# Stacked keys written by TensorE from repeated weights, maxima from the stacked operands, and queries two groups ahead

### What does this kernel compute?

```python
# x (4, 1024, 256), ctx (4, 77, 256), 16 heads of 16
def xattn(q_in, ctx):
    q, k, v = heads(q_in @ Wq + bq), heads(ctx @ Wk + bk), heads(ctx @ Wv + bv)
    attn = softmax(einsum('bhqd,bhkd->bhqk', q, k) / 4)
    return merge(einsum('bhqk,bhkd->bhqd', attn, v)) @ Wo + bo

x = x + tanh(g_xattn[0]) * L0_xattn(layernorm(x), ctx)   # biases of q, k, v are zero
x = x + tanh(g_ffn[0])   * L0_ffn(layernorm(x))          # int8 activations, ternary weights
x = x + tanh(g_xattn[1]) * L1_xattn(layernorm(x), ctx)
x = x + tanh(g_ffn[1])   * L1_moe(layernorm(x))          # top 2 of 8 experts
```

### What does the change do?

The key weights are laid out on the host so that each pair of heads appears three times (keys_w), and eight products on TensorE give the stacked keys' 96 rows at once. ScalarE evacuates them with the bias kbias as fp16, VectorE forms the low third, and VectorE writes them to KS with a mask by row in place of the 36 DMA copies. KB and KT are gone. The maxima are computed from qS and KS without their last two rows: for each of four pairs one matmul of 128 columns and one of 26. All eight groups are unrolled; transposes of x and queries of group i + 2 are worked on in slots 5 to 8 of group i, where before those of group i + 1 were in slots 0 and 1 of group i. The output path moves from slots 5, 7 and 8 to slots 1, 2 and 4, and shares the banks WF with the queries; the maxima have the banks WT. In the preparation, raw values and their selection move behind the first queries and between the first maxima.

```diff
-SLOTS = {
-    "pe": {"xh": 0, "xl": 0, "q0": 1, "q1": 1, "max": (5, 6, 7, 8, 9, 10, 11, 12), "mt": 14, "ch": 10, "cl": 11, "p0": 14, "p1": 16},
-    "act": {"x": 0, "q0": 2, "q1": 2, "c": 6, "mt": 7},
-    "dve": {"x": 1, "q0": 3, "q1": 3, "max": (3, 3, 3, 4, 4, 5, 5, 6), "stats": 1, "attend": 4, "c": 6, "out": 9, "norm": 6},
-    "pool": {"c": 4, "rsqrt": 4, "bias": 5, "x": 7, "lo": (0, 1, 2, 3, 5, 7, 9)},
-}
-
-
-def build(nc, x, ctxT, g_att, g_ffn, attn_w, attn_bcol, attn_brow, fw1, fb1, fw2, fb2,
+LO_POOL = (0, 2, 3, 5, 6, 7, 9)
+MAX_AT = {True: (4, 4, 5, 5, 6, 6, 7, 7), False: (2, 2, 3, 3, 4, 5, 5, 6)}
...
-                sp.dma_start(wraw[:, 1:3], w[:, 1:3]).then_inc(sem("kv_in"), 16)
+                sp.dma_start(kraw, keys_w[l].rearrange("(c p) n -> p c n", p=P)).then_inc(sem("kv_in"), 16)
+                sp.dma_start(wraw[:, 1], w[:, 1]).then_inc(sem("kv_in"), 16)
...
-            def stack_keys(l):
-
-                sp.wait_ge(sem("klo_ready"), KC * (l + 1))
-                sp.wait_ge(sem("ks_zero"), l + 1)
+            def max_rows(l):
...
-                stack = KS[l].rearrange("p (u g) b n -> p u (g b) n", u=NPR)
-                keys = KT.rearrange("p a g (b k) -> p a (g b) k", b=B)
-                for c0, k0, n, h in ((0, 0, NK, 0), (NK, 0, CUT, 1), (None, CUT, REM, 1)):
-                    for u in range(NPR):
-                        c = P + u * REM if c0 is None else c0
-                        for j, a in enumerate((0, 0, 1)):
-                            r0 = (2 * j + h) * HD
-                            sp.dma_start(stack[r0:r0 + HD, u, :, c:c + n], keys[(2 * u + h) * HD:(2 * u + h + 1) * HD, a, :, k0:k0 + n]
-                                         ).then_inc(sem("ks_in"), 16)
...
+            def keys(l):
                 if l:
                     pe.wait_ge(sem("ffn_out"), NT)
                 pe.wait_ge(sem("kv_in"), 16 * KV_DMAS * (l + 1))
-                for m in range(KC):
+                for q in range(NP_):
                     for c in range(KC):
-                        last = T.matmul(ps[:, m, 0:B * NK], wraw[:, 1, c, m * P:(m + 1) * P], cxt[:, c, :],
+                        last = T.matmul(ps[0:KR - 2, q, 0:B * NK], kraw[:, c, q * (KR - 2):(q + 1) * (KR - 2)], cxt[:, c, :],
                                         start=c == 0, stop=c == KC - 1)
                     last.then_inc(sem("kt_ps"), 1)
...
-                def max_scores(n, other=False):
-
-                    base_ = WT if other and n % 2 else WF
-
-                    def run():
-                        t, g = n // KC, n % KC
-                        if n == 0:
-                            pe.wait_ge(sem("qhi_ready"), KC * (gi + 1))
-                            pe.wait_ge(sem("qlo_ready"), KC * (gi + 1))
-                        else:
-                            after(pe, "max_done", GT * KC * gi + n - (1 if other else 0))
-                        for h in range(2):
-                            last = T.matmul(ps[:, base_ + h, 0:4 * NK], qT[:, 0, g, t * P:(t + 1) * P],
-                                            KB[:, b, g, h * 4 * NK:(h + 1) * 4 * NK], start=True, stop=True)
-                        last.then_inc(sem("max_ps"), 1)
-                    return run
...
+            def max_scores(l, i, n, other=False):
+
+                gi, b, t, g = i + NG * l, i // 2, n // KC, n % KC
+                bank = WF if other and n % 2 else WT
+                if n == 0:
+                    pe.wait_ge(sem("qs_in"), 16 * QS_DMAS * (gi + 1))
+                else:
+                    after(pe, "max_done", GT * KC * gi + n - (1 if other else 0))
+                for u in range(NPR):
+                    q, c0 = KC * u + g, (u % 2) * 2 * NK
+                    rows = qS[l][i % 2][0:KR - 2, q, t * P:(t + 1) * P]
+                    T.matmul(ps[:, bank + u // 2, c0:c0 + P], rows, KS[l][0:KR - 2, q, b, 0:P], start=True, stop=True)
+                    last = T.matmul(ps[:, bank + u // 2, c0 + P:c0 + 2 * NK], rows, KS[l][0:KR - 2, q, b, P + u * REM:P + (u + 1) * REM],
+                                    start=True, stop=True)
+                last.then_inc(sem("max_ps"), 1)
...
+            def group(l, i):
+                first, back, nxt, ahead = i == 0, i > 0, i + 1 < NG, i + 2 < NG
                 for n in range(NSLOT):
                     if n + 2 < NSLOT:
-                        scores(l, i, b, par, n + 2)
-                    for job in before.get(n, ()):
-                        job()
-                    values(l, i, b, par, n)
-                    for job in behind.get(n, ()):
-                        job()
-                    if n + 2 >= NSLOT and nxt is not None:
-                        scores(l, i + 1, nxt, 1 - par, n + 2 - NSLOT)
-
-            def slots(front, back):
-                before, behind = {}, {}
-
-                def put(place, job):
-                    (behind if place % 2 else before).setdefault(place // 2, []).append(job)
-                at = SLOTS["pe"]
-                if front:
-                    xh, xl, q0, q1, mxs, mt = front
-                    put(at["xh"], xh)
-                    put(at["xl"], xl)
-                    put(at["q0"], q0)
-                    put(at["q1"], q1)
-                    for n, job in enumerate(mxs):
-                        put(at["max"][n], job)
-                    put(at["mt"], mt)
-                if back:
-                    for name, job in zip(("ch", "cl", "p0", "p1"), back):
-                        put(at[name], job)
-                return before, behind
-
-            def batch(l, b, first=False, last=False):
-                before, behind = slots(query_jobs(l, 2 * b + 1, b, 1), None if first else out_jobs(l, 2 * b - 1))
-                if first and l == 0:
-                    behind.setdefault(5, []).append(weight_sums)
-                half(l, 2 * b, b, 0, before, behind, b)
-                front = None if last else query_jobs(l, 2 * b + 2, b + 1, 0)
-                half(l, 2 * b + 1, b, 1, *slots(front, out_jobs(l, 2 * b)), None if last else b + 1)
+                        scores(l, i, n + 2)
+                    if first and n < 2:
+                        (lambda: x_t(l, 1, 0), lambda: query(l, 1, 0))[n]()
+                    if back and n == 1:
+                        ctx_t(l, i - 1, 0)
+                    if back and n == 2:
+                        ctx_t(l, i - 1, 1)
+                    for k in range(GT * KC):
+                        if nxt and MAX_AT[first][k] == n and (k == 0 or MAX_AT[first][k - 1] != n):
+                            max_scores(l, i + 1, k)
+                    if l == 0 and first and n == 4:
+                        weight_sums()
+                    if back and n == 4:
+                        project_out(l, i - 1, 0)
+                    if nxt and n == (8 if first else 7):
+                        max_t(l, i + 1)
+                    values(l, i, n)
+                    for k in range(GT * KC):
+                        if nxt and MAX_AT[first][k] == n and k and MAX_AT[first][k - 1] == n:
+                            max_scores(l, i + 1, k)
+                    if first and n < 2:
+                        (lambda: x_t(l, 1, 1), lambda: query(l, 1, 1))[n]()
+                    if back and n == 4:
+                        project_out(l, i - 1, 1)
+                    if ahead and n in (5, 6):
+                        x_t(l, i + 2, n - 5)
+                    if ahead and n in (7, 8):
+                        query(l, i + 2, n - 7)
+                    if n + 2 >= NSLOT and nxt:
+                        scores(l, i + 1, n + 2 - NSLOT)
...
+                keys(l)
                 pe.wait_ge(sem("c_in"), 80)
+                x_t(l, 0, 0)
+                x_t(l, 0, 1)
+                pe.wait_ge(sem("wsplit"), 2 * l + 1)
+                query(l, 0, 0)
+                query(l, 0, 1)
+                raw_values(l)
+                pe.wait_ge(sem("ks_ready"), l + 1)
+                for n in range(GT * KC):
+                    max_scores(l, 0, n, other=True)
+                    if n % 2:
+                        select_values(l, n // 2)
+                max_t(l, 0)
+                pe.wait_ge(sem("ks_in"), 16 * (l + 1))
+                scores(l, 0, 0)
+                scores(l, 0, 1)
+                pe.wait_ge(sem("vm_ready"), B * (l + 1))
+                pe.wait_ge(sem("vr_ready"), B * (l + 1))
                 pe.wait_ge(sem("wsplit"), 2 * (l + 1))
+                for i in range(NG):
+                    group(l, i)
...
+            def keys_lo(l, q):
+                dve.wait_ge(sem("khi_ready"), KC * NPR * l + q + 1)
+                ins = V_.scalar_tensor_tensor(KH[64:KR - 2, q, :], ps[64:KR - 2, q, 0:B * NK], kb3[64:KR - 2, q:q + 1],
+                                              KH[64:KR - 2, q, :], ALU.add, ALU.subtract)
+                ins.then_inc(sem("klo_ready"), 1)
+
+            def stack_keys(l):
+                dve.wait_ge(sem("klo_ready"), KC * NPR * (l + 1))
```

(121 more changed lines are left out.)

377 lines of the change are left out of this document (166 added, 211 removed).

### What did one profiled run look like?

One profiled execution on the slowest core, in us unless ns is written; L12 is line 12 of the kernel. 1 busy time (PEld: TensorE's weight loads), 2 busy tenths in 40 slices (PEclk: granted clock), 3 DMA queues, 4 the chain that ended last, 5 costly groups with the idle time before them and its releaser, 6 DMA issues.

```text
span 1331.6 us, 29208 instructions
## 1 busy us (share of the span) xinstructions
PE 984.0 (74%) x8867; PEld 727.4 (55%) x8868; DVE 919.1 (69%) x2067; ACT 573.1 (43%) x995; POOL 628.6 (47%) x486
## 2 busy tenths in 40 slices
PE   6267877755566656478878723369999999999996
PEld 2134544432333333245545523258888888888885
DVE  4568777775888876467877579846666666666664
ACT  1234465434867894345555446213232323232321
POOL 2134566653545543356575546223444444545444
PEclk7666798866757688668898655569999999999998
DMA  2611111104111100211111058222223223322231
GB/s 80 195 34 25 26 33 40 25 1 130 48 32 48 47 17 13 43 33 27 26 46 27 1 186 275 65 65 37 42 42 48 46 43 48 48 48 45 44 47 17
DMA packets 69254, 71.30 MB, mean 54 GB/s; under 512 B 24582, under 2 KB 57736, under 8 KB 69064
## 3 DMA queue, kind: packets, MB, share of 16 engines
q1 hardware_dynamic: 48652, 42.68, 11.5%
q0 software_dynamic: 15168, 19.50, 9.2%
q10 hardware_dynamic: 5376, 8.39, 1.8%
HBM read 39.82 MB, written 18.74 MB: 44 GB/s over the span
## 4 chain that ended last, share of the span: by engine, by line
PE 49%; DVE 22%; issue 8%; ACT 6%; SPq 6%; POOL 5%; DMA 2%; DVEq 0%; POOLq 0%; ACTq 0%
PE ps L775 16%; PE ps L789 15%; DVE WE L1119 4%; PE ps L485 4%; SPq L341 3%; PE ps L559 3%; PE ps L441 2%; DVE WE L1166 2%; PE ps L540 2%; PE ps L763 1%; ACT WE L912 1%; SPq L352 1%; PE ps L537 1%; PE ps L519 1%; DVE area L1381 1%
## 5 line engine op out<-in xcount | busy, mean ns | idle before, releaser
L1000 ACT ACTIVATE X<-ps,b1t 128x256 f32<-128x256 f32 x312 | 130.7, 470 | 329.3 <-PE ps L775 329.3
L1730 POOL DMA_INDIRECT out<-area x78 | 128.8, 1652 | 207.1 <-DMA out<-area 117.8
L775 PE MATMUL ps<-area,WE 128*128 128x256 f16 x1872 | 215.1, 275 | 5.5 <-DVE area L1493 3.4
L789 PE MATMUL ps<-WE,X 128*128 x1872 | 210.6, 273 | 0.0
L1636 POOL TENSOR_TENSOR WE<-WE 128x512 f16<-128x512 f32 (+1 forms) x112 | 135.1, 1213 | 156.1 <-ACT WE L855 156.1
L775 PEld LDWEIGHTS ps<-area,WE 128*128 x1872 | 183.0, 99 | 34.4 <-issue 10.9
L789 PEld LDWEIGHTS ps<-WE,X 128*128 128x128 f16 x1872 | 181.6, 98 | 20.3
L852 ACT ACTIVATE WE<-ps 128x512 f16<-128x512 f32 (+1 forms) x160 | 95.7, 598 | 104.2 <-PE ps L537 98.7
L1119 DVE TENSOR_REDUCE WE<-ps 128x8 bf16<-128x616 f32 x128 | 101.3, 797 | 49.6 <-PE ps L485 49.1
L559 PEld LDWEIGHTS ps<-WE 128*128 128x128 f16 (+1 forms) x1920 | 76.0, 103 | 71.7 <-DVE WE L1166 35.1
L559 PE MATMUL ps<-WE 128*128 128x34 f16 (+3 forms) x1920 | 85.9, 190 | 39.5 <-DVE WE L1166 27.6
(11 more groups left out here) (228 smaller groups left out, 1887.9 us busy)
## 6 DMA issues: line engine op xcount, KB each, us to landing
WE<-WE SPq DMA_DIRECT2D x144, 64.0 KB, 2.0
area<-ew SPq DMA_DIRECT2D x16, 512.0 KB, 3.5
area<-ew ACTq DMA_DIRECT2D x16, 512.0 KB, 5.4
rows<-area SPq DMA_DIRECT2D x8, 512.0 KB, 3.1
out<-X SPq DMA_DIRECT2D x8, 512.0 KB, 6.1
X<-x SPq DMA_DIRECT2D x3, 1024.0 KB, 8.6
area<-WE SPq DMA_DIRECT2D x48, 64.0 KB, 2.0
area<-fw SPq DMA_DIRECT2D x2, 1024.0 KB, 11.6
```

The source lines that it names most:

```text
L775: last = T.matmul(ps[:, H1 + q, (m % 2) * ST:(m % 2 + 1) * ST], lw, xsT[:, par, w, c, :], start=n == 0, stop=n == 5)
L789: last = T.matmul(ps[:, YB2[s_], 0:D], hid[:, par, w, m * ST + s_ * P:m * ST + (s_ + 1) * P], rw, start=n == 0, stop=n == 3 * MC - 1)
L1000: last = A.activation(gel[:, q, v * ST:(v + 1) * ST], ps[:, 1 + q, v * ST:(v + 1) * ST], ACT.Gelu, bias=b1t[:, bass.ds(e * MC + 2 * q + v, ...
L1730: G.indirect_dma_start(out, bass.IndirectOffsetOnAxis(ap=scatter_now[:, par, s_:s_ + 1], axis=0), yb[:, par, s_, :], None, bounds_check=B ...
```

### What were the times without the change?

| | us |
|---|---|
| median of three runs | 1334.89 |
| lowest, highest | 1331.79, 1337.16 |
| time of the profiled execution | 1333.48 |
| its span | 1331.6 |
| busy TensorE matmul | 984.0 |
| busy VectorE | 919.1 |
| busy ScalarE | 573.1 |
| busy GpSimd | 628.6 |

### What was predicted before the run?

The prediction saw little room on TensorE (busy 79 of 100 us) and VectorE (78) in the groups. It took 17 us off for the preparations and 6 for sixteen groups: 1335 - 17 - 6 = 1312 us, range 1284 to 1340.

### Did it help?

The edit cost 8.3% of the run time.

The changed kernel took 1442.33 us (median of four runs, 1441.89 to 1454.9) against 1334.66 us: a ratio of 1.083, 95% interval 1.0768 to 1.0893. It is slower by 108 us.

The account below looks back on a forecast made before the run.

Parts of the forecast that it names:

- The preparation: Before each layer's groups: dropping 36 of 37 key copies gives back 10 us in the first layer, 7 in the second.
- The eight short matmuls of a maximum: In the groups: estimated at 0.65 us, 0.2 us more for each maximum, 1.6 us a group.
- the rival of a 0.8 us maximum between two reductions: In the groups: each gains 3 us of waiting and loses none, +48 - 17, or 1366 us; slower given 0.16.
- Queries two groups ahead: In the groups: removes most of TensorE's idle time before values and scores, about 2 us a group.
- net -0.4 us a group, -6 us in sixteen: In the groups: about 2 us less waiting from earlier queries against 1.6 us for the maxima's short matmuls.
- neither has much room: In the groups: TensorE is busy 79 of 100 us and VectorE 78, so both have little room.

### Why was the prediction wrong?

Main cause: the change moves the output path of each group (transposes of the attention output, its projection, its addition to X) from slots 5 to 9 into slots 1 to 5, and that move alone is enough to make the kernel slow. Put by itself into the kernel before, with keys, maxima and queries untouched, it took 1448.7 us against 1336.1 us, a ratio of 1.084 (1.081 to 1.087); the whole change took 1442.3 us and 1.083. The other way round, the changed kernel with the old order of its groups, the new keys and maxima and a third buffer for the stacked queries took 1354.9 us, and that kernel with only the output path put back at its new places 1474.9 us.

How it costs. A group runs in four stretches, here as the mean of eight middle groups, four in each layer, in us:

| from | to | before | output path alone moved | whole change |
|---|---|---|---|---|
| maxima turned | next group's first score | 5.0 | 5.1 | 4.8 |
| first score | first maximum | 8.7 | 12.7 | 11.6 |
| first maximum | last maximum | 11.1 | 14.1 | 16.8 |
| last maximum | maxima turned | 1.5 | 4.4 | 2.7 |
| the group | | 26.2 | 36.3 | 35.9 |
| of it TensorE busy | | 21.2 | 25.6 | 24.1 |

Before, the 24 matmuls of the projection (2.9 us at full clock) stood in the first stretch, where the scores of the next group have to wait anyway for the maxima to be copied and to land by DMA. At one such place it took 4.75 us with the projection in it and 5.19 us with the projection taken away: the work was free there. At its new place it stands in the run of eight maxima, where TensorE and VectorE take turns (matmuls, reduction, matmuls), and that stretch grew by 3.0 us. The stretches ahead of it and behind it grew by 4.0 and 2.9 us, since the other parts of the path stand there now. TensorE waits 1.9 us for ScalarE, whose copy of the context transposes now comes ahead of the first maximum, and 1.5 us for VectorE behind the last, where the addition to X now comes ahead of a subtraction that the values need. Meanwhile the first stretch, at the place read, has TensorE busy 2.4 of 6 us, at half clock, against 3.6 of 4 us at full clock before.

In the whole change the queries move too. Those of the group after next fill the first stretch, 4.75 us at full clock, and in their old place, between the first score and the first maximum, TensorE stands for 4.5 us instead. So the idle gap of the output path's move alone is not there, and the loss shows in the other stretches; no run moved the queries by themselves.

How much of it is the clock can be bounded only. With the output path alone moved, the groups took 525 us in place of 413. TensorE was busy 370 us in place of 316 with the same matmuls, at a mean granted clock of 0.69 in place of 0.80, and idle 156 us in place of 97. So some 53 us of the 113 are the same matmuls taking longer, which the lower clock accounts for, and 59 us are longer waits. For the whole change it is 52 us and 87 us of the 139. No run held the clock while the order changed, so how many of the waits the slower matmuls caused is not shown. In the run with the output path moved the clock fell to 0.50 at 202 us, behind 4 us in which TensorE was busy 1.85 us, stayed there through the gap and was back near 1.00 at 212 us. The Trainium skill, "TensorE: Matmul & The Clock Gate", section "HAM oscillation — how this bites in real kernels", tells of gaps that return with every piece of work and let the engine fall back to half its clock each time. The trace agrees in kind: 0.50 where the gap lies, and 1.00 at the same place before.

Point by point:

- The preparation, forecast to gain 17 us by dropping 36 key copies. Right in kind, and too small: the first score came 18 us earlier (70.2 to 52.0 us), and the stretch between the layers was 10 us shorter, 28 us in all.
- The eight short matmuls of a maximum, forecast at 0.65 us in place of 0.45. They took 0.48 us at full clock: the moving columns are 616 in both. Issued twice, they cost 0.44 us more for each maximum. The forecast's 1.6 us a group was 0.2 us, and the rival of a 0.8 us maximum between two reductions did not come either. What the stacked maxima did cost is elsewhere: in the first group of each layer the first one waits 5.0 us for the stacked queries, in first groups that are 35 us longer together. The forecast saw this wait in the preparation only.
- Queries two groups ahead, forecast to remove 2 us of waiting a group. That was read too high: of the 9.1 us of idle time before values and scores in 4.2 groups, only the 3.7 us that a DMA ended could go, 0.9 us a group; the values waited for VectorE and GpSimd. The wait for a DMA at the first score did go, but waits of another kind came: 4.1 us a group before the values (1.4 before), 1.3 us for the addition into banks that both paths now share. Moving that addition ahead of two reductions gained 8.5 and 11 us of the 108, in one run each.
- The step that failed is "net -0.4 us a group, -6 us in sixteen". It priced only what the change adds to and takes from a group, and took the places of the rest as neutral; the move of the output path was in the diff and in no term of the sum, and it alone cost 113 us. The busy share of 79 in 100 was read as "neither has much room", where the question was which stretches of the group have room and which don't. The groups grew by 139 us where 6 us less was forecast. The range's upper end, 1340 us, and the one rival priced, 1366 us, were passed by the 1442 us measured, since neither held a term for the move.

What was believed on the way and fell: the longest wait of the changed kernel, 4.5 us before the values of slot 1, came from the normalisation, which took 4.7 us beside two of GpSimd's subtractions in place of 2.1 us. With the normalisation on ScalarE the wait was gone and the kernel gained 9 us: TensorE waited longer for ScalarE and for the stacked queries instead, and its granted clock fell from 0.75 to 0.68.

What stays open: the old order with the new operands kept 465 us of groups against 413, at a granted clock of 0.69. Of these 52 us, 35 lie in the two first groups, which still had the changed order and took 42.1 and 41.4 us, and TensorE's busy time is 40 of the 52. How much of the first groups is the wait for the stacked queries, and how much their order, no run separates. Nor did a run move the queries to their new places with the output path left at the old ones.

### What carries over to other kernels?

Work that fills a wait which exists anyway, here a copy and a DMA round trip before the next group's scores, is free only at that place. Before moving it, find what the engine would do there instead, and what chain it enters: between two engines that take turns it was paid nearly in full. And the largest line in the table of waits names where a chain shows its slack, not what sets its length; a wait that another one stands behind gives back next to nothing when it is taken away.

### What did the runs show of the hardware?

- GpSimd held VectorE up for whole instructions. Four normalising instructions of 128x256 fp32 and a cast took 2.06 us alone, 4.7 us with two GpSimd subtractions beside them (2.2 and 1.2 us) and 7.6 us with four of GpSimd's operations (7.3 us together); a single instruction of 0.4 us took up to 2.4 us. The Trainium skill, "SBUF — State Buffer", section "Who interferes with whom", says that the two share a port pair which one instruction holds until it ends; the trace agrees: in the case of 4.7 us one of the four took 2.21 us beside the subtraction of 2.22 us, and the other three 0.40 us each.
- Short matmuls were no dearer than long ones with the same columns: four of 128 and four of 26 columns, each with its own weights, took 0.48 us, and two of 308 columns 0.45 us.
- The granted clock can carry a large part of the difference between two orders of the same work: busy time of the other three engines in the groups moved by at most 2.3%, while the granted clock in the groups went from 0.80 to 0.69 and TensorE's busy time in them from 316 to 370 us with the output path alone moved, 53 of the 113 us that the move cost.
